# Convolution and self-attention on eight cores: ScalarE copies a block's output one tile later in every other block

### Which function is being tuned?

```python
# x (32, 56, 56, 64); L0: depthwise 3x3 convolution without its centre tap, plus x
x = conv3x3_depthwise(x, kernel * mask) + x
# L1: self-attention over the 3136 positions of each image
xf = x.reshape(B, N, C)
f, g, h = xf @ kernel_f, xf @ kernel_g, xf @ kernel_h      # 8, 8 and 64 features
s = jnp.einsum('bnd,bmd->bnm', g, f)
beta = jax.nn.softmax(s, axis=-1)
o = jnp.einsum('bnm,bmc->bnc', beta, h)
return gamma * o.reshape(B, H, W, C) + x
```

### What does the change do?

`keep_o(a - 1)` is issued behind the exponential of tile 1 in even blocks, as before, and behind that of tile 2 in odd blocks. No instruction is added or removed.

```diff
             for u in range(done, total_units):
                 a, m = divmod(u, UNITS)
                 exponential(u)
-                if a >= 1 and m == 1:
+
+                if a >= 1 and m == 1 + a % 2:
                     keep_o(a - 1)
                 elif step_at(a, "keep_values", m):
                     keep_values(prepared_in(a), mem.prep_of(a))
```

### What does the profiler show before the change?

One profiled execution on the slowest core, in us unless ns is written; L12 is line 12 of the kernel. 1 busy time (PEld: TensorE's weight loads), 2 busy tenths in 40 slices (PEclk: granted clock), 3 DMA queues, 4 the chain that ended last, 5 costly groups with the idle time before them and its releaser, 6 DMA issues.

```text
span 486.1 us, 7325 instructions; the slowest of 8 cores (481.9 to 486.1 us)
## 1 busy us (share of the span) xinstructions
PE 451.1 (93%) x2414; PEld 151.8 (31%) x2414; DVE 378.1 (78%) x511; ACT 340.6 (70%) x456; POOL 327.2 (67%) x249
## 2 busy tenths in 40 slices
PE   6788787999999999999999999999999999999990
PEld 2444432322333223333233333322322322222330
DVE  6744969999978888798997879776867767776673
ACT  6465655577776777777777777787787777787761
POOL 6834599797995989859798243574666746556751
PEclk9757899799999999999999999999999999999997
DMA  8200000002002020020200201010100101000010
GB/s 225 76 2 1 1 1 0 1 1 49 20 12 58 1 48 20 12 57 3 47 21 10 59 20 32 19 29 20 28 22 10 39 1 30 20 15 34 2 38 26
DMA packets 22976, 13.51 MB, mean 28 GB/s; under 512 B 18170, under 2 KB 22676, under 8 KB 22804
## 3 DMA queue, kind: packets, MB, share of 16 engines
q1 hardware_dynamic: 22932, 12.99, 9.9%
HBM read 6.69 MB, written 3.30 MB: 21 GB/s over the span
## 4 chain that ended last, share of the span: by engine, by line
PE 66%; DVE 17%; issue 7%; ACT 5%; DMA 2%; SPq 1%; POOL 0%; DVEq 0%; ACTq 0%; POOLq 0%
PE turn_ps L586 42%; PE s_ps L559 13%; DVE acc_ps L981 8%; ACT p L716 2%; PE turn_ps L599 2%; PE turn_ps L581 2%; PE acc_ps L489 2%; DVE stack L870 2%; DVE y L857 1%; PE turn_ps L489 1%; DMA x<-in_x 1%; PE turn_ps L526 1%; ACT tap_out L738 1%; PE turn_ps L342 1%; DVE acc_ps L921 1%
## 5 line engine op out<-in xcount | busy, mean ns | idle before, releaser
L716 ACT ACTIVATE p<-s_ps 128x896 f32<-128x896 f32 x336 | 292.7, 918 | 98.0 <-PE s_ps L559 97.2
L586 PE MATMUL turn_ps<-p,h 128*64 128x448 f32 x1344 | 297.5, 560 | 0.0
L981 DVE TENSOR_TENSOR acc_ps<-acc_ps,p 128x896 f32<-128x896 f32 x202 | 221.8, 1098 | 42.3 <-ACT p L716 31.3
L1118 POOL TENSOR_TENSOR acc_pool<-acc_pool,p 128x896 f32<-128x896 f32 x57 | 119.3, 2093 | 49.2 <-ACT p L716 48.3
L586 PEld LDWEIGHTS turn_ps<-p,h 128*64 128x64 f32 x1344 | 80.8, 137 | 130.4 <-issue 128.0
L559 PE MATMUL s_ps<-fg 51*128 51x448 bf16 x672 | 100.7, 361 | 6.4 <-ACT p L716 3.7
L1103 POOL TENSOR_TENSOR y<-y,tap_out 128x448 f32<-128x448 f32 x70 | 89.2, 1274 | 25.9 <-ACT tap_out L738 20.1
L559 PEld LDWEIGHTS s_ps<-fg 51*128 51x128 bf16 x672 | 24.6, 93 | 125.5 <-ACT p L716 81.0
L1118 POOL TENSOR_TENSOR acc_pool<-p 128x896 f32<-128x896 f32 x13 | 29.0, 2230 | 36.6 <-ACT p L716 36.6
L1098 POOL TENSOR_SCALAR tap_out<-x,taps 128x448 f32<-128x448 f32 x56 | 45.6, 814 | 0.0
L1125 POOL TENSOR_TENSOR scaled<-o,rden 128x448 f32<-128x448 f32 x13 | 14.9, 1143 | 26.0 <-DMA rden<-rden_hop 26.0
(11 more groups left out here) (97 smaller groups left out, 247.7 us busy)
## 6 DMA issues: line engine op xcount, KB each, us to landing
rden<-rden_hop SPq DMA_DIRECT2D x26, 112.0 KB, 2.8
out<-out_block SPq DMA_DIRECT2D x13, 224.0 KB, 1.9
x<-in_x SPq DMA_DIRECT2D x1, 1682.0 KB, 10.4
x<-in_x SPq DMA_DIRECT2D x6, 232.0 KB, 5.3
fg<-stack SPq DMA_TRANSPOSE x52, 2.4
den_hop<-den SPq DMA_DIRECT2D x26, 1.8 KB
x<-in_x SPq DMA_DIRECT2D x1, 290.0 KB, 3.3
out<-out_block SPq DMA_DIRECT2D x2, 112.0 KB, 1.7
```

The source lines that it names most:

```text
L586: mm = pe.matmul(mem.o_of(a)[ch, 0:BP], mem.h[:, q, m, ch], mem.p[:, (a * FULL + m) % SLOTS, i, :], start=(m == 0), stop=False)
L716: act.activation(mem.p[:, n % SLOTS, :, :], mem.s_ps[:, u % 2, :, 0:BP], ACT.Exp)\
L981: dve.tensor_tensor(to, before, tile, ALU.add).then_inc(s["dve_sums"], 1)
L1118: pool.tensor_tensor(mem.acc_pool[:, :, :], before, tile, ALU.add).then_inc(s["pool_sums"], 1)
```

### How fast was the old version?

| what | value |
|---|---|
| time, median of 3 runs | 487.64 us (487.54 to 488.25) |
| the profiled execution's own time | 487.97 us |
| span of the profiled core | 486.1 us (all cores 481.9 to 486.1) |
| PE busy | 451.1 us, 93% |
| DVE busy | 378.1 us, 78% |
| ACT busy | 340.6 us, 70% |
| POOL busy | 327.2 us, 67% |
| PE share of the chain that ended last | 66%, DVE 17%, issue 7%, ACT 5% |
| granted TensorE clock, mean of each core | 0.958 to 0.972 |

### Did it help?

New time over old: 0.9923, so faster.

| | before | after |
|---|---|---|
| time, median | 487.99 us (6 runs, 487.54 to 489.94) | 484.48 us (6 runs, 483.10 to 485.58) |
| ratio to before, 95% interval | 1 | 0.9923 (0.9900 to 0.9946) |
| profiled execution, slowest core's span | 486.1 us | 481.2 us |
| PE share of the chain that ended last | 66% | 80% |

The profiled execution after took 483.1 us.

What follows compares the result with a forecast made beforehand. The prediction took TensorE to bound the kernel where the change acts. Six blocks at 0.61 us give 3.7 us, less about 1 us for other engines and a late exponential, leaving about 2.7 us: 485.0 us, range 483.7 to 487.0.

Steps and rivals of the forecast that it cites:

- The size per block: Odd blocks, pair after scores of tiles 3 and 4 begin: 1.09 us against 0.48 us undisturbed, a stall of 0.61 us removed.
- No new stall: Odd blocks, two tiles on: exponentials 3 and 4 end no later than before, so the stall should not reappear.
- Nothing for block 7: At the seventh block the chain of waits runs over the DMA of the features, so no gain was counted there.
- About 1 us taken off for other engines taking over: Off six blocks' 3.7 us: VectorE's sums or next denominators swallow part in some blocks; exponential 4 may come slightly late.
- The prediction's way to a slower time: Denser work lowers TensorE's granted clock; 0.5% more on its stretches ends at 489.0 us; slower by over 0.2%: chance 0.05.

### Why was the prediction right, and which of its terms missed?

**The main cause.** In each odd block TensorE lost 0.61 us because ScalarE's copy of the output stood between the two exponentials of one pair of tiles. TensorE makes two tiles' scores together, and the second of the next pair needs the buffer that the second exponential frees. With the copy behind both exponentials the time from the first scores of tiles 3 and 4 to the weighted sums behind them shrinks from 1.09 us to 0.48 us, and the time from the copy of one even block to that of the next, late in the kernel, falls from 57.02 to 56.41 us. With the new place used in three of the seven odd blocks alone, exactly those three intervals were shorter, by 0.61 us each, and the kernel ran at 0.9962 of the time before. With the copy put one tile later in the even blocks too, where that place lies inside a pair, those blocks became 0.3 us longer and the kernel ran at 0.996 of the time before instead of 0.9923. So it is the place in the pair, and not a later place, that is worth the time.

**The size per block was right.** The prediction read 0.61 us off one block of the trace of before (1.09 us less the 0.48 us of an undisturbed pair), and 0.61 us is what blocks 5, 9, 11 and 13 measured; block 3 gave the same 0.61 us against the run in which the early blocks were left as before (60.54 to 59.93 us).

**No new stall: right.** The prediction said that exponentials 3 and 4 would end no later than before. In the trace after, the next pair of scores at 444.62 us is unbroken and reaches its weighted sums in 0.48 us.

**Nothing for block 7: wrong.** The prediction left that block out because the chain of waits ran over the DMA of the features there. The interval with this block in it gained 0.70 us. The trace of before had both signs side by side (timeline at the start of block 7):

```profile
273.10 2.52 ACT L716 ACTIVATE p<-s_ps 128x896 f32<-128x896 f32 x3
273.27 0.36 PE L559 MATMUL s_ps<-fg 51*128 51x448 bf16 x2
274.15 0.36 PE L559 MATMUL s_ps<-fg 51*128 51x448 bf16 x2 [0.52 <-DMA fg<-stack]
274.45 1.72 PE L586 MATMUL turn_ps<-p,h 128*64 128x448 f32 x8
```

The second score matmuls wait "for the DMA", and the first exponential of the three (0.92 us on this kernel's mean) ends at about the same moment, 274.02 us. On core 3 of the same trace, with the same idle time, the profile names the exponential instead:

```profile
269.36 2.52 ACT L716 ACTIVATE p<-s_ps 128x896 f32<-128x896 f32 x3
269.53 0.36 PE L559 MATMUL s_ps<-fg 51*128 51x448 bf16 x2
270.41 0.37 PE L559 MATMUL s_ps<-fg 51*128 51x448 bf16 x2 [0.52 <-ACT p L716]
```

The last of these transfers was issued there at 267.64 us, and the last update of its semaphore came at 271.83 us, after those scores had started. In the trace after:

```profile
269.92 1.20 SPq L399 DMA_TRANSPOSE fg<-stack  x1
...
271.26 0.55 PE L559 MATMUL s_ps<-fg 51*128 51x448 bf16 x4
...
271.74 1.72 PE L586 MATMUL turn_ps<-p,h 128*64 128x448 f32 x8
```

The last transfer is issued at 269.92 us and, with the median of 2.4 us from issue to landing of these transfers in this kernel, would land near 272.3 us (an estimate), after all four score matmuls had started. So TensorE did not need it: by the code, tiles 3 and 4 of block 7 want the features of block 8, which were sent long before. On the profiled core the profile named the event that came last. The transfer was not awaited; it was the exponential that held the pair up. The Trainium skill, Perfetto Trace Analysis, section Identifying Performance Opportunities, advises to find the gaps of the engine that one optimizes for, to identify the semaphores behind them, and to check the source code for the dataflow as well; this case's trace agrees, since the source and not the named releaser of the 0.52 us gap tells which wait counted. The stall itself was longer in this block: on all eight cores the second scores started 1.05 us after the start of exponential 2 and not 0.96 us, and the pair took 1.17 or 1.18 us, 0.70 us over the undisturbed 0.48 us, which is what the block gave back. What made those 0.09 us was not isolated.

**About 1 us taken off for other engines taking over: wrong.** The prediction expected VectorE's sums or the denominators to swallow part of six blocks' 3.7 us. From block 3 on nothing was swallowed: the six intervals gave 0.61 us or more each, 3.9 us in all, of which 0.18 us also shows between executions without the change. VectorE's share of the chain fell from 17% to 10% after. In block 1 the stall went too (1.08 or 1.09 us to 0.48 us on all cores), but whether the kernel kept that gain could not be read: the copy of block 2 starts up to 3.8 us apart on the cores before and up to 4.8 us after. The two errors had the same sign, so the forecast gain of 2.6 us came out at 3.5 us by the medians (2.6 to 4.9 us by the interval of the ratio).

**The clock did not answer.** The prediction's way to a slower time was a lower granted clock under denser work. Its sum for this does not hold: 0.5% of TensorE's 451.1 us is 2.3 us, less than the 2.7 us that it was to outweigh, and from 485.0 us to its 489.0 us are 4.0 us, 0.9%. The windows of the trace (us, busy time of each engine, granted clock, share and rate of the DMA), before:

```profile
120.00:302.00 182.00, 179.47 (x998) 58.76 (x996) 155.69 (x219) 134.10 (x177) 137.60 (x118) 1.00 0.11 29
302.00:473.00 171.00, 169.71 (x927) 50.35 (x926) 124.60 (x143) 130.07 (x161) 102.20 (x55) 1.00 0.08 22
```

and after:

```profile
120.00:300.00 180.00, 179.50 (x1000) 58.99 (x999) 155.58 (x218) 134.95 (x177) 133.47 (x116) 1.00 0.11 28
300.00:468.00 168.00, 168.00 (x922) 49.66 (x922) 123.41 (x142) 129.22 (x161) 101.31 (x55) 1.00 0.08 22
```

The granted clock is 1.00, the 2.4 GHz level, from 120 us to the end of the last block in both kernels, on every core; the means of 0.958 to 0.972 before come from what lies ahead of these windows and behind them. Denser work inside them did not lower it. In the first 120 us it was 0.86 to 0.91 on the cores before and 0.89 to 0.93 after; what that did to the time of the whole kernel was not separated.

### What carries over to other kernels?

When one engine produces in groups of two into two buffers, and another empties them, look for side work that the second engine does between the two members of a group; put it behind the last of them. If the number of steps in a block is odd, the groups shift by one in every other block, so one fixed step number is right in only half of them. And before a block is struck from the sum because the chain runs over a DMA there, check in the code whether that wait is for this transfer at all.

### What was not expected of the hardware?

- The copy delayed the next exponential by 0.63 us (445.61 to 446.24 in the trace before), though its accumulator read takes another 0.19 us: the read, from 446.14 us, overlapped the start of the exponential. That doesn't show it to be free, as two exponentials back to back overlap too (0.92 us each, 1.73 us for both).
- TensorE's blocks repeat to 0.02 us across the eight cores from block 8 on (57.01 to 57.02 us before, 56.41 or 56.42 us after, from the copy of block 8 to that of block 10), while the first 120 us differ by 3.8 us before and 4.8 us after. An effect of 0.2 us per block can be read from one trace this way when the times of whole runs, 2.5 us apart among themselves, don't show it.
- In the even blocks ScalarE's wait of 0.31 us and the copy behind it cost TensorE about 0.2 us: with the copy a whole pair later there, and no wait ahead of it, the time from even copy to even copy fell from 56.41 us to 56.19 and 56.24 us. The whole kernel took 484.87 us against the 484.48 us of the change, which does not resolve it.
